# Routing the first batch's mixture of experts through gathered row blocks, beside a dense second batch

## Chip, core and metric

One NeuronCore of a Trainium2 chip runs the whole layer in one launch. The metric is the device time of the launch in microseconds (us). Engines are named as in the profile: PE (matrix multiply) with its weight loads PEld, DVE (vector), ACT (activation), POOL (GpSimd), SP (issues most DMAs). Each has its own queue and works through it in order; semaphores order the queues among each other.

## Reference

Two batches of 1024 rows with 512 features: 16 tiles of 128 rows, tiles 0 to 7 the first batch, 8 to 15 the second. `sa` to `gb` are six modulation rows made from a conditioning vector.

```python
h = layernorm(x) * (1 + ca) + sa
q, k, v = elu(h@Wq.T)+1, elu(h@Wk.T)+1, h@Wv.T            # 16 heads of 32
kv = sum_t k[t] v[t];  z = 1 / (q . sum_t k[t] + 1e-6)     # linear attention, sums over one batch
x = x + ga * ((q kv z) @ Wo.T)
h = layernorm(x) * (1 + cb) + sb
combine = the two largest of softmax(h / |h| @ router_w), scaled to sum 1, zero elsewhere   # 8 experts
x = x + gb * sum_e combine[:, e] * (h @ Wa[e] @ Wb[e])     # rank 128
```

A tile's attention needs `kv` and the sum of `k` over its whole batch, so it can't begin before that batch's last tile is projected.

## Kernel before

Large products run as three passes of reduced precision: an operand is split into a rounded part `hi` (copied by ACT) and a rest `lo` (subtracted by DVE, or by POOL for `wa`), and hi*hi, hi*lo and lo*hi add up in one bank. A 512 by 512 product of a tile (`project`) is then 12 matmuls of 128x512.

**Stage 1, projections** (`tile`, tiles 0 to 15): PE does `times_k`, `times_v`, `transpose_h` of the next tile, `times_q`, `add_kv`. ACT takes exponentials and copies out of the banks, DVE normalises the next tile and finishes `k` and `q` (`phi_k`, `phi_q`), POOL takes the inverse square roots (`inverse_std`), adds up `k` (`add_k`) and splits `wa` (`split_wa`). After tile 7, and again after tile 15, PE sums `k` over the rows (`sum_k`) and forms M = kv times the gated Wo (`make_m`). `floor_gate` prepares one row of the output gates in four vector operations; tiles 5, 6, 9 and 10 do one each.

**Stage 2, attention and experts** (`step`, 16 times): for every tile of both batches all eight experts are computed and weighted (dense): `experts_up` (24 matmuls of 128x512 with 8 small ones for the router logits inside), `transpose_qz` for the tile after next, `attention` of the next tile (12), `experts_down` of the tile before (24), then `transpose_h` and `transpose_s`. On DVE: `top2`, `scale_up`, `add_attention`, `norm_2`, `gate_ffn`, `rest_of_hT`, `normalise_q`, `rest_of_s`. The loops `Fori` run steps 2 to 12; the rest is written out.

The order on every engine is written out by hand; nothing reorders it.

Of the kernel before, what the change touches and what calls it, by code (L numbers as in the profile page):

```python
# [20 lines left out]
ALU = mybir.AluOpType  # L21
# [6 lines left out]
P = 128  # L28
# [12 lines left out]
def adaln_block(nc, x, c_cols, wq, wk, wv, wo, router, wa, wb, wmod, out):  # L41
# [47 lines left out]
    m_hi = at("m_hi", [P, B, KC, C], F32R, U_AT)  # L89
    m_lo = at("m_lo", [P, B, KC, C], F32R, U_AT + B * KC * ROW)  # L90
    wa_hi = at("wa_hi", [P, KC, E * R], F32R, WA_AT)
    wa_lo = at("wa_lo", [P, KC, E * R], F32R, WA_AT + KC * NB * ROW)
# [3 lines left out]
    wb_raw = at("wb_raw", [P, E, C], F32, WQKV_AT + E * ROW)  # L96
    wa_raw = at("wa_raw", [P, KC, E * R], F32, WA_AT + KC * NB * ROW)
# [22 lines left out]
    qzT_hi, qzT_lo = stage("qzT_hi", 3, F32R), stage("qzT_lo", 4, F32R)  # L120
    s_sb = stage("s_sb", 7, rows=NB)
    q_ksum = at("q_ksum", [P, C], F32, MODS_AT + (SA * B + 0) * ROW)
    qz = at("qz", [P, C], F32, MODS_AT + (SA * B + 1) * ROW)
    square = at("square", [P, C], F32, MODS_AT + (GA * B + 0) * ROW)
    ffn = at("ffn", [P, C], F32, MODS_AT + (GA * B + 1) * ROW)
# [16 lines left out]
    router_2 = small("router_2", [P, KC, 2 * E], F32R)  # L142
# [5 lines left out]
    logits_T = small("logits_T", [2 * E, P])  # L148
# [4 lines left out]
    rstd = small("rstd", [P, 1])  # L153
    den = small("den", [P, H])
# [5 lines left out]
    logit_lo = small("logit_lo", [P, E])  # L160
# [6 lines left out]
    ratio_1 = small("ratio_1", [P, 1])  # L167
    weight = small("weight", [P, 2])
    combine_0 = small("combine_0", [P, E])
    combine_1 = small("combine_1", [P, E])  # L170
    combine = small("combine", [P, E])

    with ExitStack() as ctx:
# [3 lines left out]
        direct_ps = {CA: ksum_ps, SA: kv_ps}  # L177

        m_ps = [banks[6:8] + [q_ps, kv_ps], banks[6:8] + [k_ps, v_ps]]
        up_ps = banks[0:2]  # L180
        attn_ps, t_ps, ffn_ps, logit_ps = banks[2:6]
        sT_ps = banks[6:8]
        last_ps = [ffn_ps, attn_ps]

        def sem(name):
# [8 lines left out]
        x_again = sem("x_again")  # L194
# [13 lines left out]
        router_hi_ready, router_ready = sem("router_hi_ready"), sem("router_ready")  # L208
        wa_hi_ready, wa_ready = sem("wa_hi_ready"), sem("wa_ready")
        wb_hi_ready, wb_ready = sem("wb_hi_ready"), sem("wb_ready")  # L210

        bn_ready, stats_ready, var_ready, rstd_ready = (sem(s) for s in ("bn_ready", "stats_ready", "var_ready", "rstd_ready"))
        scaled_ready, h_ready = sem("scaled_ready"), sem("h_ready")
# [13 lines left out]
        sq_ready, sq_floored, norm_ready = sem("sq_ready"), sem("sq_floored"), sem("norm_ready")  # L227
        logit_T_mm, logits_T_ready = sem("logit_T_mm"), sem("logits_T_ready")
        logit_mm, logits_ready, top2_step, ratio_ready = (sem(s) for s in ("logit_mm", "logits_ready", "top2_step", "ratio_ready"))
        up_mm, s_ready, s_transposed = sem("up_mm"), sem("s_ready"), sem("s_transposed")  # L230
        sT_hi_ready, sT_lo_ready = sem("sT_hi_ready"), sem("sT_lo_ready")
        ffn_mm, ffn_ready, out_ready, last_out_ready = (sem(s) for s in ("ffn_mm", "ffn_ready", "out_ready", "last_out_ready"))

        sp_passed, pool_passed, dve_passed, act_passed, pe_passed = (
            sem(s) for s in ("sp_passed", "pool_passed", "dve_passed", "act_passed", "pe_passed"))
# [20 lines left out]
        LOGITS = 2 * P  # L256

        CONSTANTS = 7 + P // DH + E

        TOP2 = 10  # L260

# [3 lines left out]
        def _(sp):  # L265
# [24 lines left out]
            sp.dma_start(xq[:, TB:NT, :], x_t[:, TB:NT, :]).then_inc(x_in[3], 16)  # L290
            sp.wait_ge(m_mm, KC)
            load_wo(1)
            def reload_x(n):
                sp.wait_ge(qz_ready, n + 1)
                sp.dma_start(xq[:, n, :], x_t[:, n, :]).then_inc(x_again, 16)

                wait_apart(sp, sp_passed, x_again, 16 * (n + 1))

            def store(n):
                sp.wait_ge(out_ready, n + 1)  # L300
                sp.dma_start(out_t[:, n, :], xq[:, n, :]).then_inc(out_done, 16)

            reload_x(0)
            sp.wait_ge(q_mm, NT)
            sp.dma_start(wb_raw[:], wb.rearrange("e r c -> r e c")).then_inc(wb_in, 16)
            LAG = 4
            with sp.Fori(1, LAG) as n:
                reload_x(n)
            with sp.Fori(LAG, NT) as n:
                reload_x(n)  # L310
                store(n - LAG)
            with sp.Fori(NT - LAG, NT - 1) as n:
                store(n)
            for g in range(2):
                sp.wait_ge(last_out_ready, g + 1)
                half = cols(g, C // 2)
                sp.dma_start(out_t[:, NT - 1, half], xq[:, NT - 1, half]).then_inc(out_done, 16)
            sp.wait_ge(out_done, 16 * (NT + 1))

        @block.gpsimd  # L320
        def _(pool):
# [6 lines left out]

            def inverse_std(m):
# [5 lines left out]
                nc.gpsimd.tensor_tensor(rstd[:], var_eps[:], minus_half[:], ALU.pow).then_inc(rstd_ready, 1)  # L335

# [25 lines left out]
            for b in range(B):  # L362
# [924 lines left out]
```

## Time and profile before

| | |
|---|---|
| median of 3 runs | 460.8 us (460.11 to 460.85) |
| the profiled execution | 460.23 us, of which the span from first to last instruction is 458.5 us |
| matmuls | 2208, PE busy 442.1 us (96% of the span) |
| DVE, ACT, POOL busy | 334.7, 140.8, 118.1 us |
| granted PE clock | 0.999 over the span (2.4 GHz) |

The 1.7 us between the two times lie outside the span. PE's busy time is an upper figure: the ends of pipelined matmuls are modelled, so distances from start to start are the better measure of what a group costs.

### The profile page before, as it was taken

How to read it: one execution, taken by the hardware profiler on the slowest of the kernel's cores; microseconds unless marked ns; L12 is line 12 of the kernel's file. 1: busy time of each engine (PE TensorE's matmuls, PEld its weight loads, DVE VectorE, ACT ScalarE, POOL GpSimd, SP SyncE). 2: the span in 40 equal slices, each digit the busy share in tenths (PEclk: the TensorE clock that was granted, in tenths of full speed). 3: DMA queues.
4: the chain of work that ended last, by engine and by line, in shares of the span. 5: the costliest groups of instructions: out<-in, count | busy, mean ns of one | idle time of the engine just before them, and what ended most of it. 6: DMA issues, size and time to landing. Idle time of an engine off the chain costs nothing.

```text
span 458.5 us, 7284 instructions
## 1 busy us (share of the span) xinstructions
PE 442.1 (96%) x2208; PEld 354.9 (77%) x2208; DVE 334.7 (73%) x687; ACT 140.8 (31%) x301; POOL 118.1 (26%) x157
## 2 busy tenths in 40 slices
PE   5999998999999999998999999999999999999997
PEld 2677777887888888576788888888888888888886
DVE  7777888865794454989968778777786877885643
ACT  1745554244333334540221220221222122022010
POOL 0134444343344355110211220120121022012111
PEclk9999999999999999999999999999999999999999
DMA  7999000002000000500011001101101100110001
GB/s 289 384 386 395 14 0 0 1 0 91 2 1 0 0 0 23 206 1 24 26 44 46 23 23 46 45 1 46 46 2 44 46 23 23 46 47 24 1 23 47
DMA packets 14575, 28.52 MB, mean 62 GB/s; under 512 B 1120, under 2 KB 1376, under 8 KB 14560
## 3 DMA queue, kind: packets, MB, share of 16 engines
q1 hardware_dynamic: 14560, 28.34, 17.3%
q8 instruction: 8, 0.13, 0.1%
q14 instruction: 7, 0.06, 0.0%
HBM read 24.14 MB, written 4.19 MB: 62 GB/s over the span
## 4 chain that ended last, share of the span: by engine, by line
PE 84%; DVE 6%; POOL 4%; issue 2%; ACT 2%; DMA 1%; POOLq 0%; SPq 0%; DVEq 0%; ACTq 0%
PE bank L997 31%; PE bank L1126 7%; PE bank L1127 6%; PE bank L1143 6%; PE bank L1158 6%; PE bank L1152 6%; PE bank L1153 6%; PE bank L982 3%; PE bank L1183 3%; PE bank L1048 2%; PE bank L976 2%; PE bank L1080 2%; PE bank L1133 2%; PE bank L1105 1%; POOL var_eps L333 1%
## 5 line engine op out<-in xcount | busy, mean ns | idle before, releaser
L333 POOL TENSOR_SCALAR var_eps<-mean_var 128x1 f32<-128x1 f32 x32 | 16.4, 512 | 228.0 <-DVE mean_var L668 227.8
L997 PE MATMUL bank<-w_hi,hT_hi 128*128 128x512 f32 x192 | 55.6, 411 | 0.0
L1126 PE MATMUL bank<-wa_hi,hT_hi 128*128 128x512 f32 x128 | 54.1, 423 | 0.1
L997 PE MATMUL bank<-w_lo,hT_hi 128*128 128x512 f32 x192 | 51.7, 391 | 0.1
L997 PE MATMUL bank<-w_hi,hT_lo 128*128 128x512 f32 x192 | 51.5, 390 | 0.0
L1127 PE MATMUL bank<-wa_lo,hT_hi 128*128 128x512 f32 x128 | 50.1, 392 | 0.0
L1152 PE MATMUL bank<-wb_hi,sT_hi 128*128 128x512 f32 x112 | 43.6, 389 | 0.0
L1153 PE MATMUL bank<-wb_lo,sT_hi 128*128 128x512 f32 x112 | 43.6, 389 | 0.0
L997 PEld LDWEIGHTS bank<-w_lo,hT_hi 128*128 128x128 f32 x192 | 36.0, 188 | 8.4 <-DVE w_lo L686 0.5
L997 PEld LDWEIGHTS bank<-w_hi,hT_lo 128*128 128x128 f32 x192 | 36.0, 188 | 7.7
L682 DVE TENSOR_TENSOR hT_lo<-bank,hT_hi 128x512 fp32r<-128x512 f32 x32 | 22.1, 690 | 26.4 <-ACT hT_hi L443 26.4
L997 PEld LDWEIGHTS bank<-w_hi,hT_hi 128*128 128x128 f32 x192 | 33.9, 189 | 6.6 <-issue 1.4
L443 ACT ACTIVATE hT_hi<-bank 128x256 fp32r<-128x256 f32 x64 | 21.1, 381 | 56.6 <-PE bank L997 41.2
L677 DVE SCALAR_TENSOR_TENSOR h<-h,rstd,mods 128x512 f32<-128x512 f32 x32 | 25.0, 781 | 17.0 <-POOL rstd L335 15.3
L1143 PE MATMUL bank<-wa_hi,hT_lo 128*128 128x512 f32 x128 | 31.7, 389 | 0.0
L346 POOL TENSOR_TENSOR k_acc<-k_acc,k_sb 128x512 f32<-128x512 f32 x14 | 23.7, 1690 | 17.8 <-DVE k_sb L712 17.8
L537 ACT ACTIVATE square<-h 128x512 f32<-128x512 f32 x16 | 10.1, 632 | 58.9 <-DVE h L677 58.9
L1143 PEld LDWEIGHTS bank<-wa_hi,hT_lo 128*128 128x128 f32 x128 | 24.0, 188 | 5.0
L1158 PE MATMUL bank<-wb_hi,sT_lo 128*128 128x512 f32 x112 | 27.7, 389 | 0.0
L1126 PEld LDWEIGHTS bank<-wa_hi,hT_hi 128*128 128x128 f32 x128 | 24.0, 188 | 4.5 <-issue 0.5
L1127 PEld LDWEIGHTS bank<-wa_lo,hT_hi 128*128 128x128 f32 x128 | 24.2, 189 | 3.4
L673 DVE SCALAR_TENSOR_TENSOR h<-xq,mean_var,mods 128x512 f32<-128x512 f32 (+1 forms) x32 | 23.9, 748 | 2.1 <-ACT mods L435 1.4
(134 smaller groups left out, 847.7 us busy)
## 6 DMA issues: line engine op xcount, KB each, us to landing
xq<-x SPq DMA_DIRECT2D x18, 256.0 KB, 2.6
wmod_raw<-wmod SPq DMA_DIRECT2D x4, 1024.0 KB, 15.1
out<-xq SPq DMA_DIRECT2D x15, 256.0 KB, 2.0
wmod_raw<-wmod SPq DMA_DIRECT2D x4, 512.0 KB, 5.1
wo_f<-wo SPq DMA_DIRECT2D x2, 1024.0 KB, 10.5
wa_raw<-wa SPq DMA_DIRECT2D x1, 2048.0 KB, 17.4
xq<-x SPq DMA_DIRECT2D x1, 2048.0 KB, 20.0
wb_raw<-wb SPq DMA_DIRECT2D x1, 2048.0 KB, 9.2
```

Source lines behind the costliest of these rows:

```text
L346: nc.gpsimd.tensor_tensor(k_acc[:], k_acc[:], k_sb[:], ALU.add).then_inc(k_added, 1)
L443: nc.scalar.activation(hT_hi[:, cols(g, C // 2)], hT_ps[:, cols(g, C // 2)], ACT.Copy).then_inc(hT_hi_ready, 1)
L673: nc.vector.scalar_tensor_tensor(out=h[:], in0=src, scalar=mean_var[:, 0:1], in1=scale, op0=ALU.subtract, op1=ALU.mult).then_inc(scaled_re ...
L677: nc.vector.scalar_tensor_tensor(out=h[:], in0=h[:], scalar=rstd[:, 0:1], in1=shift, op0=ALU.mult, op1=ALU.add).then_inc(h_ready, 1)
L682: nc.vector.tensor_tensor(hT_lo[:], hT_ps[:], f32(hT_hi[:]), ALU.subtract).then_inc(hT_lo_ready, 1)
L997: last = mm(dst, part[:, cols(k)], w_of(k), start=(part is hi and w_of is w_hi_of and k == 0), stop=(part is passes[2][0] and w_of is pass ...
L1126: mm(up_ps[j][:], hT_hi[:, cols(k)], wa_hi[:, k, cols(j, C)], start=(k == 0), stop=False)
L1127: mm(up_ps[j][:], hT_hi[:, cols(k)], wa_lo[:, k, cols(j, C)], start=False, stop=False)
L1143: last = mm(up_ps[j][:], hT_lo[:, cols(k)], wa_hi[:, k, cols(j, C)], start=False, stop=(k == KC - 1))
L1152: mm(ffn_ps[:], sT_hi[:, e, :], wb_hi[:, e, :], start=(e == 0), stop=False)
L1153: mm(ffn_ps[:], sT_hi[:, e, :], wb_lo[:, e, :], start=False, stop=False)
L1158: last = mm(ffn_ps[:], sT_lo[:, e, :], wb_hi[:, e, :], start=False, stop=(e == E - 1))
```

## The change

The first batch's eight dense expert steps are replaced. Its attention (tile i) moves into the projections of the second batch (tile i + 9): each of the eight new `step(i)` also normalises the result, routes its rows with a single-pass 32-bit product (`route`, `choose`), gives every row a slot in one of eight per-expert lists (`positions`, `find_slots`), and writes row, weight and target to a table in device memory (`scatter_rows`), and the normalised rows themselves (`store_rows`). When the eight tiles are done, `make_tables` turns the counts into 23 blocks of 128 rows, each of one expert. Between the pieces of the dense steps 9 to 14 of the second batch, the blocks are worked off: POOL gathers a block's rows by an indirect DMA, PE transposes it (4), multiplies by the expert's `Wa` in 32 bit (4 products of 128x128) and by its `Wb` in three passes (3 matmuls of 128x512), DVE weights and gates the result, POOL scatters it to `parts`. PE, ACT and SP read a block's expert or first row from memory into a register (`value_load`). At the end the two parts of every row are loaded back (4 MB) and added (`finish`). The steps of stage 2 are written out, without `Fori`. Also, one `floor_gate` moves from tile 9 to tile 6 and one from tile 10 to tile 8, and `Wb` and `Wa` are loaded at other points.

The diff, cut to its core:

```diff
+        SLOTS = {9: ((), (), (), (0,)), 10: ((1,), (2, 3), (4,), (5,)), 11: ((6,), (7, 8), (9,), (10,)),
+                 12: ((11,), (12, 13), (14,), (15,)), 13: ((16,), (17, 18), (19,), (20,)), 14: ((21,), (22,), (), ())}
...
+            def gather_block(s):
...
+                pool.wait_ge(meta_in[s % MBLK], rounds(s, MBLK))
+                if s >= XBLK:
+                    pool.wait_ge(xT_mm, s - XBLK + 1)
+                nc.gpsimd.indirect_dma_start(
+                    out=x_blk[:, s % XBLK, :], out_offset=None, in_=h_rows[:, :],
...
+            def block_slot(s):
+
+                if s + 3 < BLOCKS:
+                    gather_block(s + 3)
+                if s >= 1:
+                    scatter_block(s - 1)
...
+            def step(i):
...
+                square_rows(i)
+                store_rows(i)
+                if t + 1 < NT:
+                    split_hT(t + 1, (q_mm, t + 1))
+                copy_h2T(i)
+                if t < NT:
+                    phi_parts_q(t)
...
-            tile(TB - 3, 0, gate=0)
-            tile(TB - 2, 0, gate=1)
+            tile(TB - 3, 0, gates=(0,))
+            tile(TB - 2, 0, gates=(1, 2))
...
             phi_k(TB)
-            rest_of_hT(TB + 1)
-            phi_q(TB)
...
+            floor_gate_row(3)
...
+            def block_slot(s):
+
+                rest_of_up(s)
+                if s >= 1:
+                    gate_y(s - 1)
+
+            def finish(n):
+
+                dve.wait_ge(part_in[n // 2], 64)
+                nc.vector.tensor_tensor(xq[:, n, :], xq[:, n, :], part[n][0][:], ALU.add).then_inc(half_added, 1)
+                dve.wait_ge(half_added, n + 1)
+                nc.vector.tensor_tensor(xq[:, n, :], xq[:, n, :], part[n][1][:], ALU.add).then_inc(out_ready, 1)
...
+            def step(i):
+                t = i + TB + 1
+                if t <= NT:
+                    phi_q(t - 1)
+                if t + 1 < NT:
+                    statistics(t + 1, xq[:, t + 1, :])
+                if i + 1 == TB:
+                    mask_kv(1)
+                    dve.wait_ge(ksum_ready, B)
+                normalise_q(i + 1)
+                if i >= 1:
+                    choose(i - 1)
+                if t < NT:
+                    phi_k(t)
+                if t + 1 < NT:
+                    modulate(t + 1, xq[:, t + 1, :], mods[:, CA, 1, :], mods[:, SA, 1, :])
+                add_attention(i)
+                statistics_2(i)
+                rest_of_qz(i + 1)
+                modulate_2(i)
+                if i >= 1 and i < TB - 1:
+                    end_rows(i - 1)
+                    find_slots(i - 1)
+                if t == NT - 2:
+                    gate_wo(1)
+                if i == TB - 1:
+                    rest_of_m(1)
+                    end_rows(i - 1)
+                    find_slots(i - 1)
+                if t + 1 < NT:
+                    rest_of_hT(t + 1)
...
             dve.wait_ge(ksum_ready, 1)
+            dve.wait_ge(wo_gated, 1)
             normalise_q(0)
...
+            for n in range(TG // 2):
+                finish(n)
+            dve.wait_ge(ffn_added, TB - 1)
...
+            for n in range(TG // 2, TG):
+                finish(n)
...
+            def transpose_block(s):
+
+                pe.wait_ge(blk_in[s % XBLK], rounds(s, XBLK))
+                wait(pe, xT_ready, s)
...
+            def block_up(s):
+
+                pe.wait_ge(wa_copied, s + 1)
+                pe.wait_ge(xT_ready, s + 1)
+                wait(pe, up_ready, s)
...
+            def expert_of(s):
+
+                return pe.value_load(blk_expert[0:1, s:s + 1], min_val=0, max_val=E - 1)
...
+                if s + 1 < BLOCKS:
+                    transpose_block(s + 1)
+                pe.wait_ge(logits_ready, i + 1)
+                block_up(s)
+                if s >= 1:
+                    block_down(s - 1, expert.pop(s - 1))
+                expert[s] = expert_of(s)
...
             def transpose_s(i):
...
+                done = blocks_before(i + 1)
+                if done:
+                    pe.wait_ge(xT_ready, min(done + 1, BLOCKS))
+                    wait(pe, y_ready, BLOCKS if done == BLOCKS else done - 1)
...
+            def step(i):
+                t = i + TB + 1
+                if t < NT:
+                    times_k(t)
+                if t == NT - 1:
+                    sum_k(1)
+                attention(i)
...
+                    transpose_qz(i + 1)
...
+                    positions(i - 1)
+                if t < NT:
+                    times_v(t)
+                    if t + 1 < NT:
+                        transpose_h(t + 1)
+                    times_q(t)
+                if i == TB - 1:
+                    make_m(1)
+                transpose_h2(i)
+                if t < NT:
+                    add_kv(t, t - TB)
+                if i < TB - 1:
+                    route(i)
...
+            times_v(TB)
+            transpose_h(TB + 1)
+            transpose_qz(0)
+            times_q(TB)
+            add_kv(TB, 0)
```

In `dense_step(i)` the four entries of `SLOTS[i]` stand, on PE, after `transpose_qz`, after `attention`, between the two halves of `experts_down`, and after it; the other engines have them at the matching places.

## Rows read from the trace of the kernel before

**Rows 1.** The page: PE's busy time, and the chain that ended last.

```profile
PE 442.1 (96%) x2208; PEld 354.9 (77%) x2208; DVE 334.7 (73%) x687; ACT 140.8 (31%) x301; POOL 118.1 (26%) x157
PE 84%; DVE 6%; POOL 4%; issue 2%; ACT 2%; DMA 1%; POOLq 0%; SPq 0%; DVEq 0%; ACTq 0%
```

**Rows 2.** Chain in order of time, the same piece of two dense steps (start, length).

```profile
245.33 1.82 PE bank L1143 x8
261.67 1.82 PE bank L1143 x8
```

**Rows 3.** Timeline of PE over one projection tile, and the next tile's start.

```profile
116.20 1.17 PE L997 MATMUL bank<-w_hi,hT_hi 128*128 128x512 f32 x4
...
121.74 0.60 PE L982 MATMUL bank<-ident,h 128*128 128x128 f32 x4
122.10 1.17 PE L997 MATMUL bank<-w_hi,hT_hi 128*128 128x512 f32 x4
...
124.94 1.05 PE L1048 MATMUL bank<-k_sb,v_sb 128*128 128x128 f32 x8
125.74 0.48 PE L997 MATMUL bank<-w_hi,hT_hi 128*128 128x512 f32 x1
```

**Rows 4.** Timeline, all engines: the first and last of floor_gate's four; vector beside POOL.

```profile
77.28 1.27 POOL L346 TENSOR_TENSOR k_acc<-k_acc,k_sb 128x512 f32<-128x512 f32 x1
77.41 1.68 DVE L677 SCALAR_TENSOR_TENSOR h<-h,rstd,mods 128x512 f32<-128x512 f32 x1 [0.83 <-POOL rstd L335]
...
79.62 0.41 DVE L654 TENSOR_SCALAR gate_sign<-mods 128x512 f32<-128x512 f32 x1
...
82.23 0.69 DVE L660 SCALAR_TENSOR_TENSOR mods<-mods,gate_sign 128x512 f32<-128x512 f32 x1
```

**Rows 5.** Timeline of DVE: statistics, wait for POOL, modulate, phi_k of tile 8.

```profile
104.63 0.69 DVE L665 BATCH_NORM_STATS2 bn<-xq 128x6 f32<-128x512 f32 x1
105.35 0.18 DVE L668 BATCH_NORM_AGGREGATE mean_var<-bn 128x2 f32<-128x6 f32 x1
...
107.16 0.75 DVE L677 SCALAR_TENSOR_TENSOR h<-h,rstd,mods 128x512 f32<-128x512 f32 x1 [0.84 <-POOL rstd L335]
...
110.89 0.68 DVE L712 SCALAR_TENSOR_TENSOR k_sb<-exp_k,relu_k 128x512 f32<-128x512 f32 x1
```

**Rows 6.** Timeline, all engines, around the end of the projections; normalise_q is five operations from 184.16.

```profile
182.44 0.60 ACT L469 ACTIVATE exp_q<-bank 128x512 f32<-128x512 f32 x1 [2.10 <-PE bank L997]
...
183.56 0.69 DVE L717 SCALAR_TENSOR_TENSOR xq<-exp_q,relu_q 128x512 f32<-128x512 f32 x1 [2.49 <-ACT relu_q L470]
...
184.16 0.69 DVE L792 TENSOR_TENSOR q_ksum<-xq,mods 128x512 f32<-128x512 f32 x1
...
186.71 0.68 DVE L747 TENSOR_TENSOR kv_sb<-bank,head_mask 128x512 f32<-128x512 f32 x1
```

**Rows 7.** Timeline of PE: the first matmul of `experts_up` in steps 0, 1 and 2.

```profile
194.76 0.47 PE L1126 MATMUL bank<-wa_hi,hT_hi 128*128 128x512 f32 x1
...
203.71 0.47 PE L1126 MATMUL bank<-wa_hi,hT_hi 128*128 128x512 f32 x1
...
224.18 0.48 PE L1126 MATMUL bank<-wa_hi,hT_hi 128*128 128x512 f32 x1
```

**Rows 8.** The line of `project`, by operation: register work of PE's queue in steps 2 to 12.

```profile
L997 PEldq FUSED_REGOPS  x44: 46/49/111, 228.1 to 392.2; - x44
```

**Rows 9.** Timeline of PEld: first weight loads of attention in step 2.

```profile
230.97 0.77 PEld L997 LDWEIGHTS bank<-m_hi,qzT_hi 128*128 128x128 f32 x4
```

**Rows 10.** DMA issues: line, KB each, median us to landing.

```profile
xq<-x SPq DMA_DIRECT2D x18, 256.0 KB, 2.6
...
wb_raw<-wb SPq DMA_DIRECT2D x1, 2048.0 KB, 9.2
```

**Rows 11.** Timeline of DVE: rest_of_s of the last tile, and the last operation.

```profile
449.32 1.29 DVE L871 TENSOR_TENSOR sT_lo<-bank,sT_hi 128x512 fp32r<-128x512 f32 x2 [0.37 <-ACT sT_hi L556]
...
455.91 0.42 DVE L949 TENSOR_TENSOR xq<-xq,ffn 128x256 f32<-128x256 f32 x1
```

More of the change, by code:

```diff
@@ L899, in step @@
-                if has_third:
+                    between = [lambda: rest_of_qz(i + 2)] if i + 2 < NT else []
+                    norm_2(i + 1, between + [lambda s=s: block_slot(s) for s in b])
+                for s in c:
+                    block_slot(s)
+                gate_ffn(i - 1)
+                for s in d:
+                    block_slot(s)
+                if i + 1 < NT:
+                    rest_of_hT(dense(i + 1))
+                if i == LAST_STEP:
+                    gate_y(BLOCKS - 1)
@@ L900, in step @@
+                if i + 3 < NT:
                     normalise_q(i + 3)
@@ L920, in _ @@
-            scale_up(0)
-            rest_of_hT(NT + 1)
-            dve.wait_ge(ksum_ready, B)
-            normalise_q(2)
-            rest_of_s(0)
+            dve.wait_ge(route_consts, ROUTE_CONSTS)
+            for i in range(TG):
+                step(i)
+            normalise_q(TG + 1)
+            add_attention(TG)
+            norm_2(TG, (lambda: rest_of_qz(TG + 1), lambda: choose(TG - 1)))
+            end_rows(TG - 1)
+            find_slots(TG - 1)
+            rest_of_hT(dense(TG))
@@ L925, in _ @@
+            make_tables()
+            add_attention(TG + 1)
+            norm_2(TG + 1)
+            top2(TG)
+            scale_up(TG)
+            rest_of_hT(dense(TG + 1))
+            normalise_q(TG + 2)
+            rest_of_s(TG)
             rest_of_wb(0)
-            top2(1)
-            rest_of_qz(2)
+            top2(TG + 1)
+            rest_of_qz(TG + 2)
             rest_of_wb(1)
-            normalise_q(3)
-            add_attention(2)
-            norm_2(2)
-            rest_of_qz(3)
@@ L933, in _ @@
-            scale_up(1)
-            gate_ffn(0)
-            rest_of_hT(NT + 2)
-            normalise_q(4)
-            rest_of_s(1)
-            with dve.Fori(2, NT - 3) as i:
-                step(i, True, True, True, True)
-            for i in range(NT - 3, NT):
-                step(i, True, i + 1 < NT, i + 2 < NT, i + 3 < NT)
-            wait(dve, out_ready, NT - 1)
+            normalise_q(TG + 3)
+            add_attention(TG + 2)
+            norm_2(TG + 2)
+            rest_of_qz(TG + 3)
@@ new lines, in _ @@
+            transpose_h(TB + 1)
+            transpose_qz(0)
+            times_q(TB)
+            add_kv(TB, 0)
+            pe.wait_ge(router_in, 16)
+            pe.wait_ge(route_consts, ROUTE_CONSTS)
+            for i in range(TG):
+                step(i)
+            attention(TG)
+            route(TG - 1)
+            transpose_qz(TG + 1, (qzT_lo_ready, TG + 1))
+            positions(TG - 1)
+            pe.wait_ge(qzT_lo_ready, TG + 2)
+            transpose_h(dense(TG))
+            attention(TG + 1)
@@ new lines, in _ @@
+            totals()
+            pe.wait_ge(router_ready, 2)
+            pe.wait_ge(wa_ready, 2 * TB)
+            experts_up(TG)
+            transpose_h(dense(TG + 1))
+            transpose_s(TG)
+            experts_up(TG + 1, midway=lambda: transpose_qz(TG + 2, (hT_lo_ready, dense(TG + 1) + 1)))
+            attention(TG + 2)
+            first_experts_down(lambda: transpose_qz(TG + 3, (qzT_lo_ready, TG + 3)))
+            for s in SLOTS[TG + 1][3]:
+                block_slot(s, TG + 1)
```

924 lines of the change are left out of this document (663 added, 261 removed).

## The prediction, made before the changed kernel was seen running

> **What bounds the kernel now.** I read the page first: PE is busy for 96% of the span, and the chain that ended last is 84% PE with nothing else above 6% [rows 1]. Then that chain in order of time: the same piece of work recurs every 261.67 - 245.33 = 16.34 us [rows 2], the length of one dense step. Then the timelines of PE and DVE, to price single pieces by distance from start to start: in stage 1 a tile takes 125.74 - 116.20 = 9.54 us, two products of 512x512 (24 matmuls) 5.54, four transposes 0.36, and add_kv, eight half-products in 32 bit, 0.80 [rows 3]. So a matmul of 128x512 costs 0.23 us, a product 2.77. PE is the bound in both stages; DVE works for 73% of the span [rows 1] and waits in between. What the reader should look for is whether that stays so when work leaves PE and DVE gets more.
>
> **Removed.** Eight dense steps: 8 x 16.34 = **-130.7 us** [rows 2]. Their attention comes back below.
>
> **The start, tiles 6 to 8.** Tile 6 gets a second floor_gate. Its four operations take 82.92 - 79.62 = 3.3 us [rows 4]. DVE's work in such a tile is some 8.4 us (phi_q and phi_k 0.6 each, statistics 0.95, modulate with its wait 2.3, rest_of_hT 0.7, one gate 3.3) [rows 4 to 6]; with 11.7 it outlasts PE's 9.54 by 2.2, and times_k(7) waits for hT_lo. Bounds 0 and 3.3; I take 2.0. In tile 8, transpose_qz(0) stands in PE's queue before times_q(8). PE is there at about 112.6; DVE ends phi_k at 111.6 [rows 5], then does a gate (3.3) and normalise_q (186.71 - 184.16 = 2.55) [rows 4, 6]: 117.4. PE waits 4.9, everything behind it too, and the transposes add 0.3. Together +7.2: times_k(9) starts at 123.4, not 116.2. POOL's new constants (some fifteen short operations) end before that, unless they take 0.6 us each.
>
> **Steps 0 to 5.** PE: four products 11.1, three sets of transposes 1.1, add_kv 0.8, route and positions (12 half-products at 0.1 or less) 0.8, together 13.8 us per step [rows 3]. DVE's order decides more. From phi_q to the end of modulate_2: phi_q 0.6, statistics 0.95, normalise_q 2.55, choose 1.25 (a small operation, like the aggregate, is 0.18 long), phi_k 0.6, modulate 1.45, add_attention 0.7, bn_stats 0.72; then the way over POOL from the aggregate to the second half of modulate_2, 107.16 - 105.35 = 1.81, and that half, 0.75 [rows 5, 6]. POOL's add_k falls on modulate: there such an operation took 1.68 instead of 0.75 us [rows 4], +0.9; split_wa touches modulate_2, +0.3. Sum 12.6. Then the loop closes over ACT: behind the normalised rows stand square_rows (0.7), the issue of store_rows (0 to 0.6, I take 0.35), split_hT (0.6), copy_h2T (0.5), and only then phi_parts_q, from which DVE's phi_q starts 183.56 - 182.44 = 1.1 later [rows 6], with the transposes' latency hidden under the square: 3.4. A step is **16.0 us**, PE idle for two of them. Bounds: 13.8 (PE alone) and 17.2 (a second POOL pass stretches DVE by 0.9, and the store's issue costs 0.6). Step 0 has no choose and starts 1.8 after times_k(9): modulate_2(0) ends at 136.5; five steps on, modulate_2(5) at 216.5.
>
> **Steps 6 and 7 and the passage.** From modulate_2(5), in us: end_rows, find_slots, gate_wo(1) (four passes, 2.3) and rest_of_hT delay phi_q(14) to 4.3; phi_k(15) ends at 9.4. sum_k(1) now stands before attention(6) and waits for POOL's add_k(15), 1.3 [rows 4]: attention(6) runs from 11.2 to 13.95, times_q(15) ends at 20.05, phi_q(15) starts at 22.45. DVE alone then sets the pace: to the end of modulate_2(7) 31.5, rest_of_m(1) 34.0, end_rows and find_slots 35.4, normalise_q(9) 37.95, add_attention(8), statistics, rest_of_qz, choose(7), modulate 43.0. transpose_h, attention(9): experts_up(8) starts at 46.4, that is at 262.9. Before, the first one starts at 194.76 [rows 7]. With the start included: (262.9 - 194.76) = **+68.1 us**.
>
> **First dense steps.** make_tables (13 small dependent operations, 3.3) and its wait for totals stand before norm_2(9) and top2(8); scale_up(8) ends 11.7 after experts_up(8) starts, the next experts_up 12.6 after it, instead of 203.71 - 194.76 = 8.95 [rows 7]: **+3.7**. The rest to step 10, 20.5 before [rows 7], gets block 0 with the first transposes and a copy in the way: **+2.5**.
>
> **Blocks.** On PE: transposes 0.36, four products in 32 bit 0.8 (as add_kv), three matmuls 0.69, 0.1 for the change of kind: 1.95; 22 of them **+42.9**. Waits: in the pair of each step the second block_up needs rest_of_up of the first, which DVE reaches only after add_attention, statistics and rest_of_qz (0.8 us late); transpose_s waits for gate_y of the last block but one, behind gate_ffn and a rest_of_up (0.55). Four steps 5.4, step 14 with its last gate_y 1.4: **+6.8**. Five blocks make a step of 27.4 us; DVE and ACT have room in it, so gates, copies and splits of a block cost nothing; without that cover a block's DVE work (0.25 and 0.75) would be 23 us. Indirect DMAs: no row shows one. Below, a POOL pass of 1.27 [rows 4]; above, the 2.6 us in which 256 KB land [rows 10]. With ten of them and POOL's other 3 us, a step of 27.4 hides up to 2.4 each; I take 1.3, cost 0. A gathered block lands some 1.5 us before PE wants it.
>
> **Register loads on PE.** No row shows a value_load. Below: 0; above: a round trip like the 2.6 us of a DMA [rows 10], 60 us for 23. What hides it: PE's queue did its register work for attention at 228.1, the weights it feeds were loaded at 230.97 [rows 8, 9]; the queue runs 2.9 us ahead of the array. Only in the pair, after the late waits, is that lead short: **+2** in all.
>
> The Trainium skill, page "DMA: Bandwidth & Descriptors", section "Latency and other measured facts", gives a register load (tensor_load) a floor of about 600 ns; nothing in this trace shows it. Hidden it changes nothing; bare it would be 23 x 0.6 = 13.8 us, an estimate from that page, and the sum 12 higher.
>
> **Tail.** After the last rest_of_s (449.32) DVE does finish for four tiles, two dependent passes of 0.7 each, then the last halves, then four more: 449.32 + 1.2 + 5.6 + 1.75 + 5.5 = 463.3 against 456.3 before [rows 11], **+7.2** with the larger last store. The 4 MB of parts take about twice the 9.2 us of 2 MB [rows 10], and have some 20 us.
>
> **Sum.** -130.7 + 68.1 + 3.7 + 2.5 + 42.9 + 6.8 + 2 + 7.2 = +2.5. Span 458.5 + 2.5 = 461.0, run 462.7; the median of the runs is 0.6 above the profiled one: **463 us**.
>
> **Rivals.** *PE sets steps 1 to 5* (ends on the other side): if the loop over ACT and POOL is shorter than I make it, PE's 13.8 with small waits gives 14.2 per step, 9 us less: **454**. For it: every size but that loop is a row; against it: each link has a row too. It decides from 15.5 us per step downwards.
>
> *POOL is the bound in the block steps.* Ten indirect DMAs of 2.6 us and 3 us of other work are 29 us, 1.6 above a step, four times: **470**; it decides from 2.4 us each. DVE's passes that hold POOL up ([rows 4] show the reverse) speak for it, POOL's idle 74% [rows 1] against it. The Trainium skill, page "SBUF — State Buffer", section "A bandwidth-pool intuition that's wrong (but worth ruling out)", has a POOL DMA of 0.6 us take 3.1 beside a vector copy, since POOL can't write the descriptors meanwhile; at that, an estimate from the page, a step is 34 us and the run 489; no row shows such a DMA.
>
> *PE's register loads lie bare.* If PE has to drain before a load, each shows some of a round trip of 2.6 us [rows 10]; at a third of it 23 loads are 20 us, 18 more than counted: **481**. From 0.4 us bare each the run is above the forecast's 470. Against it stands the lead of 2.9 us [rows 8, 9].
>
> **Chances.** The forecast 0.50 (457 to 470), PE-set steps 0.27 (448 to 459), POOL-bound 0.13 (467 to 480 and above), bare loads 0.10. Runs of this kernel differ by 0.2%, 0.9 us, about what a measurement can tell from no change: 459.9 to 461.7 is the same. Of the forecast's half, 0.09 lies below, 0.10 within, 0.31 above. Faster 0.27 + 0.09 = 0.36, same 0.10, slower 0.31 + 0.13 + 0.10 = 0.54. Range 450 to 480; some 0.1 is left out at either side.
>
> **What would show it.** times_k(9) near 123 with PE idle before transpose_qz(0); steps of 16 us with PE idle before transpose_h2 and DVE idle before phi_q, released by ACT; experts_up(8) near 263; block steps near 27.4; DVE as the last engine with finish behind the final tile. Wrong would make me: steps of 14 us; indirect DMAs that keep POOL busy or make PE wait for blk_in; idle PE behind each block whose releaser is PE's own queue.

## The result, and the profile after

The changed kernel takes 466.96 us (median of 4 runs, 466.77 to 467.25), the kernel before 460.59 (4 runs, 460.11 to 460.85): a ratio of 1.0142, 95% interval 1.0127 to 1.0157. The change makes it 1.4% slower. The forecast was 463.0: the right side, inside the range, but of 6.4 us it had seen 2.2, and even the side was luck, as the part on the prediction shows.

The page of the changed kernel, against [rows 1]: PE's busy time, the granted clock in 40 slices of 11.6 us (tenths of full speed), and the chain that ended last.

```profile
PE 414.2 (89%) x2131; PEld 332.4 (71%) x2131; DVE 341.2 (73%) x738; ACT 161.1 (35%) x338; POOL 182.7 (39%) x225
...
PEclk9999999999799999999799788999999999999997
...
PE 45%; DVE 29%; issue 11%; ACT 7%; POOL 7%; DMA 1%; ACTq 0%; POOLq 0%; DVEq 0%; SPq 0%
```

PE lost 28 us of work, but the chain went from 84% PE to 45% PE and 29% DVE: waits came in. New as well is what the line PEclk shows. In the kernel before it read 9 in all 40 slices:

```profile
PEclk9999999999999999999999999999999999999999
```

Now it falls in slice 11, in slice 20 and in slices 23 to 25 (and in the last one, where PE has run out of work). The same in stretches (window, length, busy time of PE, PEld, DVE, ACT and POOL, then the granted clock, DMA share, GB/s):

```profile
116.00:128.00 12.00, 8.73 (x33) 7.25 (x34) 4.72 (x7) 2.13 (x5) 2.32 (x5) 0.72 0.36 122
128.00:140.00 12.00, 11.60 (x60) 9.25 (x59) 10.34 (x17) 3.52 (x9) 6.35 (x8) 1.00 0.11 36
140.00:214.00 74.00, 72.59 (x388) 60.28 (x387) 68.83 (x162) 24.27 (x57) 41.00 (x52) 1.00 0.17 35
214.00:230.00 16.00, 10.61 (x44) 7.41 (x43) 10.26 (x26) 4.41 (x10) 8.15 (x7) 0.81 0.20 35
...
257.00:265.00 8.00, 5.63 (x17) 4.78 (x18) 4.64 (x20) 3.27 (x6) 3.54 (x6) 0.57 0.19 24
265.00:280.00 15.00, 11.01 (x54) 8.66 (x53) 12.04 (x39) 3.16 (x9) 5.51 (x7) 0.84 0.16 38
```

0.57 is nearly the lower of the two levels, 1.2 GHz, over a whole stretch. The timeline of PE shows what stands ahead of each fall (start, length, work; in brackets the idle time before it and who ended it):

```profile
119.27 1.11 PE L1607 MATMUL bank<-ident,qz 128*128 128x128 f32 x4 [5.34 <-DVE qz L1141]
120.03 2.06 PE L1496 MATMUL bank<-w_hi,hT_hi 128*128 128x512 f32 x4
...
126.07 1.17 PE L1496 MATMUL bank<-w_hi,hT_hi 128*128 128x512 f32 x4
...
226.00 2.07 PE L1570 MATMUL bank<-k_acc,ones 128*128 128x512 f32 x2 [5.16 <-POOL k_acc L544]
227.08 2.69 PE L1496 MATMUL bank<-m_hi,qzT_hi 128*128 128x512 f32 x4
...
258.84 0.59 PE L1639 MATMUL bank<-own_sum,before_it 128*128 128x8 f32 x2 [2.71 <-DVE own_sum L1182]
...
261.12 2.06 PE L1496 MATMUL bank<-m_hi,qzT_hi 128*128 128x512 f32 x4
...
265.85 0.48 PE L1704 MATMUL bank<-wa_hi,hT_hi 128*128 128x512 f32 x1
...
277.17 1.97 PE L1768 MATMUL bank<-ident,s_sb 128*128 128x128 f32 x8 [3.28 <-DVE s_sb L1316]
278.79 0.78 PE L1704 MATMUL bank<-wa_hi,hT_hi 128*128 128x512 f32 x1
```

Behind the first and the third of these waits, four matmuls of a product take 2.06 us; at full speed they take 1.17 [rows 3], as again from 126.07 on. Behind the second they take 2.69, and behind the fourth eight transposes take 1.97; the first experiment below has 1.49 and 1.09 in these places, at full speed. PE's sum in the forecast had the waits, but every matmul behind them at full speed.

The steps of DVE: the second half of modulate_2 in steps 0, 1, 4 and 5, and behind the second of them the copy in end_rows. modulate_2 recurs every 15.16 us (15.5 once), where 16.0 was forecast.

```profile
137.75 0.98 DVE L1162 SCALAR_TENSOR_TENSOR rows<-rows,rstd,mods 128x512 f32<-128x512 f32 x1
152.90 0.98 DVE L1162 SCALAR_TENSOR_TENSOR rows<-rows,rstd,mods 128x512 f32<-128x512 f32 x1
...
153.87 1.18 DVE L1190 COPY meta<-token_no 128x4 uint32<-128x4 uint32 x1
...
198.75 0.98 DVE L1162 SCALAR_TENSOR_TENSOR rows<-rows,rstd,mods 128x512 f32<-128x512 f32 x1
213.91 0.98 DVE L1162 SCALAR_TENSOR_TENSOR rows<-rows,rstd,mods 128x512 f32<-128x512 f32 x1
```

Two block steps in the chain, against [rows 2]: 335.25 - 307.42 = 27.83 us where a dense step alone took 16.34.

```profile
307.42 1.85 PE bank L1724 x8
...
335.25 1.85 PE bank L1724 x8
```

And the end on DVE, against [rows 11]: from rest_of_s(15) to the end of the span 465.0 - 449.07 = 15.93 us, before 458.5 - 449.32 = 9.18. DVE now runs without a pause to the last finish.

```profile
449.07 1.29 DVE L1325 TENSOR_TENSOR sT_lo<-bank,sT_hi 128x512 fp32r<-128x512 f32 x2 [0.38 <-ACT sT_hi L831]
...
461.87 0.69 DVE L1267 TENSOR_TENSOR xq<-xq,part 128x512 f32<-128x512 f32 x1
```

The points that the forecast named (us from the span's start); the last column is the first experiment below:

| | forecast | changed kernel | with PE kept busy |
|---|---|---|---|
| times_k(9) starts | 123.4 | 126.07 | 123.36 |
| modulate_2(0) ends | 136.5 | 138.73 | 136.04 |
| modulate_2(5) ends | 216.5 | 214.89 | 212.20 |
| attention(6) starts | 227.7 | 227.08 | 223.91 |
| experts_up(8) starts | 262.9 | 265.85 | 258.87 |
| experts_up(9) starts | 275.5 | 278.79 | 271.04 |
| experts_up(10) starts | 298.5 | 302.55 | 294.83 |
| span ends | 461.0 | 465.0 | 457.4 |

From experts_up(10) to the end the changed kernel takes 162.45 us and the forecast had 162.5. The miss lies before that, in the start and between step 6 and experts_up(10).

### The profile page after: what moved, and what is told of

It reads as the page before. It is cut to its first block, busy times and chain, and to the rows that moved or that the text cites. A ratio compares the mean times of both kernels' runs of the same rounds, so it can differ in the third digit from the quotient of the medians.

```text
span 465.0 us, 6890 instructions
## 1 busy us (share of the span) xinstructions
PE 414.2 (89%) x2131; PEld 332.4 (71%) x2131; DVE 341.2 (73%) x738; ACT 161.1 (35%) x338; POOL 182.7 (39%) x225
## 4 chain that ended last, share of the span: by engine, by line
PE 45%; DVE 29%; issue 11%; ACT 7%; POOL 7%; DMA 1%; ACTq 0%; POOLq 0%; DVEq 0%; SPq 0%
PE bank L1496 12%; PE bank L1662 5%; PE bank L1704 3%; PE bank L1705 3%; PE bank L1733 2%; PE bank L1724 2%; PE bank L1739 2%; PE bank L1734 2%; DVE bn L999 2%; PE bank L1653 2%; POOL var_eps L523 2%; PE bank L1768 2%; DVE h L1018 2%; DVE den L1133 1%; ACT hT_hi L705 1%
## 5 line engine op out<-in xcount | busy, mean ns | idle before, releaser
L621 POOL DMA_INDIRECT parts<-y_blk,meta_blk x23 | 23.4, 1019 | 58.8 <-DVE y_blk L1252 53.4
L1704 PE MATMUL bank<-wa_hi,hT_hi 128*128 128x512 f32 x64 | 28.2, 440 | 0.3 <-ACT hT_hi L705 0.3
L613 POOL DMA_INDIRECT x_blk<-h_rows,meta_blk x23 | 25.3, 1099 | 5.5 <-issue 4.1
L1705 PE MATMUL bank<-wa_lo,hT_hi 128*128 128x512 f32 x64 | 25.9, 405 | 0.0
L1662 PE MATMUL bank<-xT_blk,wa_blk 128*128 128x128 f32 x184 | 24.6, 277 | 1.1 <-ACT wa_blk L851 1.1
L790 ACT ACTIVATE qzT_hi<-bank 128x512 fp32r<-128x512 f32 x16 | 9.6, 598 | 42.2 <-PE bank L1607 33.6
L1662 PEld LDWEIGHTS bank<-xT_blk,wa_blk 128*128 128x128 f32 x184 | 22.4, 192 | 2.0 <-issue 1.9
L1152 DVE TENSOR_TENSOR xq<-xq,bank 128x512 f32<-128x512 f32 x16 | 10.9, 680 | 17.5 <-PE bank L1496 17.5
L602 POOL DMA_INDIRECT slots<-meta,slot x16 | 19.4, 1212 | 8.7 <-DVE slot L1206 4.6
L1058 DVE SCALAR_TENSOR_TENSOR xq<-exp_q,relu_q 128x512 f32<-128x512 f32 (+1 forms) x16 | 14.5, 906 | 10.4 <-ACT relu_q L732 10.4
```

The costliest lines, as they stand in the source:

```text
L602: nc.gpsimd.indirect_dma_start(out=slots[:, :], out_offset=bass.IndirectOffsetOnAxis(ap=slot[:, n % ROWS, k:k + 1], axis=0), in_=meta[:, n ...
L613: nc.gpsimd.indirect_dma_start(out=x_blk[:, s % XBLK, :], out_offset=None, in_=h_rows[:, :], in_offset=bass.IndirectOffsetOnAxis(ap=meta_b ...
L621: nc.gpsimd.indirect_dma_start(out=parts[:, :], out_offset=bass.IndirectOffsetOnAxis(ap=meta_blk[:, s, 0:1].bitcast(U32), axis=0), in_=y_b ...
L1662: last = mm(up_ps, wa_blk[:, s % WBLK, cols(k)], xT_blk[s % 2][:, cols(k)], start=(k == 0), stop=(k == KC - 1))
L1704: mm(all_up_ps[j][:], hT_hi[:, cols(k)], wa_hi[:, k, cols(j, C)], start=(k == 0), stop=False)
L1705: mm(all_up_ps[j][:], hT_hi[:, cols(k)], wa_lo[:, k, cols(j, C)], start=False, stop=False)
```

## The experiments

**PE kept busy while it waits (e1).** Is it the clock, or do the waits themselves and DVE set these stretches? Constant weights and matmuls that nobody reads fill PE's idle time; no wait is removed.

```diff
+            def pad(dst, w_of, count):
+                for c in range(count):
+                    mm(dst[:], ones_r[:], w_of(c % KC), start=(c == 0), stop=(c == count - 1))
...
+            pe.wait_ge(q_parts, TB)
+            pe.wait_ge(m_ready, KC)
+            pad(q_ps, lambda k: w_hi[:, Q, k, :], 22)
             transpose_qz(0)
             times_q(TB)
...
                 if t == NT - 1:
+                    pe.wait_ge(v_ready, t)
+                    pad(v_ps, lambda k: w_hi[:, V, k, :], 22)
                     sum_k(1)
...
+            pad(ffn_ps, lambda k: m_hi[1][:, k, :], 11)
             positions(TG - 1)
...
+            pad(ffn_ps, lambda k: m_hi[1][:, k, :], 13)
             transpose_s(TG)
```

> Nothing is moved. PE only gets extra matmuls of 128x512 with a constant weight into banks that nobody reads, in four places where it stood idle in the changed kernel: 22 before transpose_qz(0), 22 before sum_k(1), 11 before positions(7), 13 before transpose_s(8). The waits themselves stay. Theory A (the forecast lacked the price of idle time on the clock: after PE has stood still the granted clock falls to 1.2 GHz and what follows runs at half speed): the granted clock of 116:128, 214:230 and 257:280 is near 1.00 instead of 0.72, 0.81 and 0.57 to 0.84; times_q(8) takes 2.8 instead of 5.1 us, so times_k(9) starts near 123.8 instead of 126.07; attention(6) and attention(9) take 2.75 instead of 4.9 and 4.6; the whole is 4 to 8 us shorter, about 461. Theory B (DVE's late work sets these stretches, and PE's slower matmuls lie beside it): the whole stays within 1 us of 467, whatever the clock. Theory C (the clock falls in these stretches for another reason than PE's standing still): the clock stays low there in spite of the extra matmuls.

460.04 us (10 runs), a ratio to the kernel before of 0.9994 (0.9982 to 1.0006): 68 useless matmuls make the changed kernel 6.9 us faster. The same windows of this kernel, in which its work stands 3 to 7 us earlier:

```profile
116.00:128.00 12.00, 11.65 (x57) 9.52 (x56) 7.25 (x12) 3.21 (x7) 3.59 (x6) 1.00 0.36 124
...
214.00:230.00 16.00, 15.75 (x73) 12.38 (x74) 10.27 (x23) 3.35 (x7) 6.66 (x7) 1.00 0.18 18
...
257.00:265.00 8.00, 8.00 (x43) 6.32 (x42) 5.67 (x18) 2.52 (x4) 3.45 (x6) 1.00 0.01 2
```

And its timeline of PE at the start, and at attention(6):

```profile
113.60 5.26 PE L1457 MATMUL bank<-w_hi,ones_r 128*128 128x512 f32 x22
119.20 0.66 PE L1611 MATMUL bank<-ident,qz 128*128 128x128 f32 x4 [0.35 <-DVE qz L1141]
119.61 1.17 PE L1500 MATMUL bank<-w_hi,hT_hi 128*128 128x512 f32 x4
...
123.36 1.17 PE L1500 MATMUL bank<-w_hi,hT_hi 128*128 128x512 f32 x4
...
223.91 1.49 PE L1500 MATMUL bank<-m_hi,qzT_hi 128*128 128x512 f32 x4
```

transpose_qz(0) still starts at 119.2, so what it waits for comes no earlier; but times_q(8) is over in 2.85 us instead of 5.1, and everything after follows. Theory A holds, B (DVE sets the time anyway) and C (another reason for the low clock) fall. By the table's columns the clock cost 2.7 us at the start, 2.2 around sum_k(1) (phi_q(15) starts 4.9 earlier in all), 2.1 in attention(9) and its neighbours, 0.8 at experts_up(9): 465.0 - 457.4 = 7.6 of the span.

**The start in another order (e2).**

```diff
-            transpose_qz(0)
+            pe.wait_ge(m_ready, KC)
             times_q(TB)
             add_kv(TB, 0)
+            transpose_qz(0)
...
-            split_qz(0)
             phi_parts_q(TB)
+            split_qz(0)
```

> One edit at the start: on PE transpose_qz(0) stands behind times_q(8) and add_kv(8) instead of before them (on ACT split_qz(0) behind phi_parts_q(8) accordingly). Theory A: the wait for normalise_q(0) is covered by 3.7 us of work, the clock has no reason to fall, times_k(9) starts near 119.8 instead of 126.07, modulate_2(0) ends near 132.5 instead of 138.73, and the run is 5.5 to 6.5 us shorter, about 461. Theory B (DVE, with floor_gate and normalise_q ahead of rest_of_hT(9), sets step 0): times_k(9) moves by no more than 3 and the run by no more than 3, to 464 or above.

461.15 us (10 runs), ratio 1.0011 (0.9999 to 1.0022). times_k(9) starts at 119.51, modulate_2(0) ends at 132.10, experts_up(10) starts 5.95 earlier than in the changed kernel.

```profile
119.10 0.66 PE L1607 MATMUL bank<-ident,qz 128*128 128x128 f32 x4 [1.70 <-DVE qz L1141]
119.51 1.17 PE L1496 MATMUL bank<-w_hi,hT_hi 128*128 128x512 f32 x4
```

The transposes come no earlier: it is DVE that they wait for. But 3.9 us of PE's work now stand ahead of it, and after the remaining 1.70 us the matmuls run at full speed. Theory A holds.

**sum_k(1) later (e3).**

```diff
                 if t < NT:
                     times_k(t)
-                if t == NT - 1:
-                    sum_k(1)
                 attention(i)
...
+                    if t == NT - 1:
+                        sum_k(1)
                     times_q(t)
...
-                if t == NT - 1:
-                    sum_k_out(1)
                 split_qz(i + 1)
...
                     copy_v(t)
+                if t == NT - 1:
+                    sum_k_out(1)
```

> One edit in step 6: sum_k(1) stands between times_v(15) and times_q(15) instead of before attention(6) (on ACT sum_k_out(1) behind copy_v(15) accordingly). Theory A: the 5.2 us in which PE waits for add_k(15) go, and with them the low clock of attention(6): attention(6) starts near 220.6 instead of 227.1 and takes 2.75 instead of 4.9; phi_q(15) starts 6 to 8 us earlier (near 233.5 instead of 240.6); experts_up(8) and the end follow by 5 to 7: about 461. Theory B (DVE's work between phi_k(15) and experts_up(8) sets the passage): experts_up(8) moves by less than 2.5, the run is 464.5 or above.

459.93 us (10 runs, 457.7 to 462.3, a wider spread than in the other kernels), ratio 0.9994 (0.9971 to 1.0017). attention(6) starts at 219.72 and takes 2.73 us, phi_q(15) starts at 232.25 instead of 240.58. In the changed kernel:

```profile
240.58 0.69 DVE L1058 SCALAR_TENSOR_TENSOR xq<-exp_q,relu_q 128x512 f32<-128x512 f32 x1 [2.46 <-ACT relu_q L732]
```

And here:

```profile
219.72 1.07 PE L1496 MATMUL bank<-m_hi,qzT_hi 128*128 128x512 f32 x4
...
222.45 0.60 PE L1607 MATMUL bank<-ident,qz 128*128 128x128 f32 x4
...
232.25 0.69 DVE L1058 SCALAR_TENSOR_TENSOR xq<-exp_q,relu_q 128x512 f32<-128x512 f32 x1 [2.73 <-ACT relu_q L732]
```

Of these 8.3 us, 1.0 was there before the edit begins (modulate_2(5) ends 1.0 earlier, since the clock came back sooner at the start in this execution); the edit gives 7.4. Filling this wait (e1) gave back 2.2: so 2.2 of this place is the clock and some 5 the wait itself, which held up DVE as well. Theory A holds.

**make_tables later (e4).**

```diff
-            make_tables()
+            count_rows()
             add_attention(TG + 1)
...
             rest_of_s(TG)
+            make_tables()
             rest_of_wb(0)
```

(`count_rows` is the first operation of make_tables.)

> One edit in the passage: of make_tables only its first operation stays where it was, the other twelve (3.1 us) stand behind rest_of_s(8). Theory A: norm_2(9) and top2(8) start 3.2 earlier, transpose_s(8) stands near 274 instead of 277.17 with almost no idle time before it, the clock stays up, experts_up(9) starts near 274.9 instead of 278.79; some 3 us of this are asked for again on DVE before experts_up(10), so experts_up(10) comes 1 to 4 earlier than 302.55: the run is 1 to 4 shorter, about 464.5. Theory B (DVE is the only bound from experts_up(8) to experts_up(10), the order of its work doesn't matter): experts_up(10) and the run stay within 0.7 of what they were.

466.72 us (4 runs), ratio 1.0124 (1.0105 to 1.0144): no gain. experts_up(9) does start at 274.52, 4.3 earlier (0.4 of it was there at experts_up(8)), and the clock of 265:280 is 1.00; but experts_up(10) starts at 302.32, 0.2 earlier. The timeline of PE shows where it was given back:

```profile
273.67 1.10 PE L1773 MATMUL bank<-ident,s_sb 128*128 128x128 f32 x8 [1.16 <-DVE s_sb L1320]
274.52 0.47 PE L1709 MATMUL bank<-wa_hi,hT_hi 128*128 128x512 f32 x1
...
286.53 1.20 PE L1501 MATMUL bank<-m_hi,qzT_lo 128*128 128x512 f32 x4 [3.11 <-DVE qzT_lo L1147]
```

DVE reaches rest_of_qz(10) 3.1 us too late for attention(10). So far as this order goes, DVE is the bound between experts_up(8) and experts_up(10), and moving make_tables is worth nothing: theory B. That DVE is the only bound there isn't shown: the lower clock only moved as well (0.92 in 280:302, where the changed kernel has 0.96), and e1, which kept it up, made the same stretch 0.7 shorter with DVE's order as it was.

**Without PE's register loads (e5).**

```diff
-                return pe.value_load(blk_expert[0:1, s:s + 1], min_val=0, max_val=E - 1)
+                return s % E
```

> PE's 23 register loads are left out: a block's Wb is taken from the expert with the number s modulo 8, a constant of the program, instead of the expert read from memory (so the blocks multiply by the Wb of another expert; work and order on every engine stay). Theory A (the loads lie behind the lead of PE's queue): the run stays within 1 of 467.0, the five block steps at 27.8 each. Theory B (the forecast's term of +2, or bare loads): 465 or, bare at a third of a round trip, about 449; a block step then shrinks by 0.3 or by 4.

466.65 us (4 runs), ratio 1.012 (1.0095 to 1.0144). The block steps, read at the last part of experts_up, take 334.89 - 307.14 = 27.75 us instead of 27.83: five loads cost 0.08 us, hardly more than such steps differ among themselves (27.80 to 27.85 in the changed kernel).

```profile
307.14 2.01 PE L1724 MATMUL bank<-wa_hi,hT_lo 128*128 128x512 f32 x8
...
334.89 1.98 PE L1724 MATMUL bank<-wa_hi,hT_lo 128*128 128x512 f32 x8
```

The loads are all but free, as theory A has it; the +2 of the forecast is 0.4 at most (23 loads at 0.08 for five; the medians of the runs are 0.3 apart). That it is the lead of PE's queue that hides them is argued and not shown.

**Less work on PE in the steps (e6).**

```diff
+                if two:
+                    passes = [passes[0], passes[2]]
...
-                project_h(V, v_ps, w_lo_ready=(w_lo_ready, 2) if first else None).then_inc(v_mm, 1)
+                two = isinstance(i, int) and TB + 2 <= i <= TB + 6
+                project_h(V, v_ps, w_lo_ready=(w_lo_ready, 2) if first else None, two=two).then_inc(v_mm, 1)
```

> In steps 1 to 5 times_v (tiles 10 to 14) goes without its third pass, the one with the rest of Wv: four matmuls of 128x512 less on PE, 0.91 us per step (v is then less exact). Theory A (PE sets the steps): modulate_2 recurs every 14.3 to 14.5 us instead of 15.16, the run is 3 to 4 shorter. Theory B (DVE's order with the loop over ACT and POOL sets them): the period stays at 15.0 to 15.2 and PE's idle time per step grows from 0.23 to 0.9 or more; the run stays within 1.

One run, 466.92 us. modulate_2 recurs every 15.16 us as before; PE now waits 0.5 us for it in each step, and 0.24 for ACT as before. DVE sets the steps.

```profile
153.85 0.66 PE L1627 MATMUL bank<-ident,rows 128*128 128x128 f32 x4 [0.52 <-DVE rows L1162]
169.02 0.66 PE L1627 MATMUL bank<-ident,rows 128*128 128x128 f32 x4 [0.54 <-DVE rows L1162]
```

**Less beside DVE in the steps (e7).**

```diff
                 inverse_std_2(i)
-                if i + 1 < TB:
-                    split_wa(i + 1)
                 inverse_norm(i)
...
             inverse_std(dense(TG))
+            for t in range(1, TB):
+                split_wa(t)
             scatter_rows(TG - 1)
```

> POOL does split_wa(1) to split_wa(7) after step 7 instead of one in each step; nothing else is moved (experts_up(8) must wait for the last of them, so the passage gets longer: only the steps are to be read). In the steps DVE's second half of modulate_2 should fall from 0.98 to 0.75 and the copy in end_rows from 1.18 to 0.16. Theory A (PE sets the steps): the period of modulate_2 falls by no more than 0.25, to 14.9, all of PE's idle time. Theory B (DVE sets them): it falls by more than that if PE allows, and at the least to PE's 14.9; together with the run in which PE has less work this tells which of the two has the longer loop.

Only the steps are read here (the run, 470.02 us, has the longer passage in it). DVE's two stretched passes shrink as expected, and the period falls to 14.92 us, no further, though DVE now has 0.77 us of idle time before phi_q:

```profile
152.33 0.75 DVE L1162 SCALAR_TENSOR_TENSOR rows<-rows,rstd,mods 128x512 f32<-128x512 f32 x1
...
167.99 0.16 DVE L1190 COPY meta<-token_no 128x4 uint32<-128x4 uint32 x1
...
170.81 0.69 DVE L1058 SCALAR_TENSOR_TENSOR xq<-exp_q,relu_q 128x512 f32<-128x512 f32 x1 [0.77 <-ACT relu_q L732]
```

So DVE's loop is 15.16 long and PE's 14.92: two bounds 0.24 apart. Taking 0.9 us of work from PE buys nothing, taking 1.2 from DVE buys 0.24.

**The gains together, and a new end (e10 to e12).** e10 has the edits of e2 and e3, the padding of e1 in the passage, and a new order of the last passes: finish(0) and finish(1) in DVE's idle time before the last gate_ffn, finish(6) and finish(7) on POOL.

```diff
+                if i == NT - 1:
+                    finish(0)
+                    finish(1)
                 gate_ffn(i - 1)
...
+            for j in range(2):
+                n = TG - 2 + j
+                pool.wait_ge(part_in[n // 2], 64)
+                nc.gpsimd.tensor_tensor(xq[:, n, :], xq[:, n, :], part[n][0][:], ALU.add).then_inc(pool_half, 1)
...
```

> Four edits together: transpose_qz(0) behind times_q(8) and add_kv(8); sum_k(1) between times_v(15) and times_q(15); extra matmuls that nobody reads before positions(7) (11) and before transpose_s(8) (13); and a new end: finish(0) and finish(1) on DVE before the last gate_ffn, where DVE stood idle for 4.1 us, finish(6) and finish(7) on POOL. If the three places at which PE's clock fell are independent, the single gains add up: 5.9 at the start, 7.9 for sum_k(1), 2.9 in the passage; the end gives 4 to 5 (DVE's last pass near 457.3 instead of 462.6 on the same clock of the tail). Sum 20.7 to 21.7: a run of 445.8, 3.2% under the kernel before. If the gains overlap (DVE becomes the bound as soon as the waits go), 450 to 456.

450.84 us (5 runs), ratio 0.9809 (0.9789 to 0.9829). experts_up(10) starts at 285.76, 16.8 earlier; the single gains are 6.65 at modulate_2(5) (e2), 7.4 from there to phi_q(15) (e3) and 2.8 from there to experts_up(10) (e1), together 16.9. They do add up. The end did not give its 4 to 5: from rest_of_s(15) to the end it is 447.9 - 432.38 = 15.5 instead of 15.93. POOL's passes run beside DVE's, which take 0.43 and 0.69 us in the changed kernel, and stretch them:

```profile
436.69 1.07 DVE L1459 TENSOR_TENSOR xq<-xq,ffn 128x256 f32<-128x256 f32 x1
...
438.96 1.44 DVE L1459 TENSOR_TENSOR xq<-xq,ffn 128x256 f32<-128x256 f32 x1
440.32 1.74 DVE L1275 TENSOR_TENSOR xq<-xq,part 128x512 f32<-128x512 f32 x1
```

Two further kernels settle this: e11 lets SP store tiles 6 and 7 before 4 and 5, e12 leaves POOL out of it and puts finish(4) between the two last halves.

> The kernel with the four edits, and SP stores tiles 6 and 7 (finished by POOL) before tiles 4 and 5. In the kernel with the four edits the last store ended 3.8 us after DVE's last pass instead of 2.4, because two finished tiles stood behind tile 5 in SP's queue. Theory A (SP's order ate a part of the end): from rest_of_s(15) to the end of the span 14.2 instead of 15.5 us, the run 1.3 shorter, 449.5. Theory B (the last transfers themselves are the bound): no change.

> The kernel with the four edits, but POOL finishes no tile: DVE does finish(0) and finish(1) in its idle time before the last gate_ffn, finish(2) and finish(3) after rest_of_s(15), finish(4) between the two last halves, finish(5) to finish(7) at the end. Theory A (POOL's passes beside DVE's ate the gain: 1.07, 1.44 and 1.74 us for passes of 0.42 and 0.69): DVE's last pass ends 10.9 us after rest_of_s(15) starts instead of 11.7, the span 13.3 after it, the run is 2 shorter than with POOL, 448.6. Theory B (DVE's six tiles in a row are the longer way): the end is the same or later than with POOL's help, 450.8 or more.

e11: 449.06 us (4 runs), ratio 0.9755 (0.9739 to 0.9772), the end 447.9 - 433.60 = 14.3. e12: 448.62 us (4 runs), ratio 0.9743 (0.9727 to 0.9759), the end 447.1 - 433.68 = 13.4. Both theories A hold: read from rest_of_s(15) to the end, SP's order was worth 1.2 us, and DVE alone is 0.9 faster than with POOL's help. Of the second step the runs show less: the medians are 0.4 apart and the two intervals overlap. e12 is 2.6% under the kernel before and about 3.9% under the changed one.

## Why the prediction was off

**The step that failed** is the +68.1 for the start, the steps and the passage up to experts_up(8); it measured 265.85 - 194.76 = 71.1. It held two errors of opposite sign: it put what a wait does to the speed of PE's matmuls behind it at nothing, which cost 7.0, and it made DVE's steps too long, by 4.2 in all.

- *Waits priced by their length alone.* "PE waits 4.9, everything behind it too, and the transposes add 0.3. Together +7.2": the wait was 5.3, but the start came to +9.9, because transpose_qz(0) and most of times_q(8) ran at the lower clock (5.1 us instead of 2.85 for times_q(8); add_kv(8), 0.92 long, was back at full speed). "attention(6) runs from 11.2 to 13.95": it started 12.2 after modulate_2(5) and took 4.9 us instead of 2.75. attention(9) likewise. Shown by e1: +7.0 to experts_up(8), +7.6 in all.
- *Steps of 16.0 us.* They took 15.16 (five of them 3.8 us less than forecast, step 0 0.4). The 12.6 from phi_q to the end of modulate_2 is 12.4; the way back over ACT is 2.8 instead of 3.4 (the parts that the forecast lists for it, 0.7, 0.35, 0.6, 0.5 and 1.1, add up to 3.25). The issue of store_rows, counted with 0.35, lies beside ACT's own work in the trace (0.33 from 153.92, square_rows from 153.91), and ACT's passes follow each other faster than their lengths add up: from square_rows to the first pass of phi_parts_q 1.64 us, for passes of 2.06.

With the clock kept up, the rest of the forecast stands within a few tenths: times_k(9) at 123.36 (123.4 forecast), from modulate_2(5) to experts_up(8) 46.7 (46.4), to experts_up(10) 36.0 (35.6), to the end 162.6 (162.5). So the sum goes 461.0 - 4.0 (steps and step 0, against 0.3 of the passage) + 0.4 = 457.4, and + 7.6 for the clock = 465.0. Without the clock's share the change would have been no slower than the kernel before (e1). So the right side was luck: with steps as long as they were measured, the forecast's own sum gives 463 - 4.2 = about 459, below the kernel before. The 123.4 for times_k(9) was met in part by luck too: tile 6 cost 0.85 less than priced, and DVE had q for transpose_qz(0) some 0.6 later.

The Trainium skill, page "TensorE: Matmul & The Clock Gate", section "Why this matters for your kernels", warns that too long an idle gap of PE between matmuls puts the array back to half its rate. The windows above agree: 0.72 behind 5.34 us of idle time, 1.00 once it is filled. The forecast listed that gap and did not ask this of it.

**Tile 6** with its second floor_gate cost 103.99 - 102.84 = 1.15 at times_k(8) instead of 2.0. **First dense steps**, +3.7: 278.79 - 265.85 = 12.94 against 12.6; the rest to step 10, +2.5: 302.55 - 278.79 = 23.76, which is 3.3 above the 20.5 of before. **Blocks**, 1.95 each: 2.0; the block step 27.83 against 27.4. **Tail**, +7.2: 15.93 - 9.18 = 6.75. That the 162.45 us from experts_up(10) on meet the forecast is luck: four steps of five blocks are together 1.7 longer than priced, the loads 1.6 or more cheaper, the tail 0.45 shorter.

**Rivals.** *PE sets the steps*: by e6 it does not, but it stands 0.24 behind. Its own work is 14.9 per step, not 13.8; route and positions alone are 1.3 instead of 0.8. *POOL is the bound in the block steps*: no. The gathers take 1.10 us each, the scatters 1.02, and POOL is busy for 55.4 of the 128 us from 302 to 430. The Trainium skill, page "SBUF — State Buffer", section "A bandwidth-pool intuition that's wrong (but worth ruling out)", has a POOL DMA take 3.1 us beside a vector copy; no run here shows this, as DVE copies no rows in the block steps. Beside the vector work that it does there, no gather held POOL for more than 1.32 us and no scatter for more than 1.09. These are the groups by line:

```profile
L621 POOL DMA_INDIRECT parts<-y_blk,meta_blk x23 | 23.4, 1019 | 58.8 <-DVE y_blk L1252 53.4 <-issue 5.4
L613 POOL DMA_INDIRECT x_blk<-h_rows,meta_blk x23 | 25.3, 1099 | 5.5 <-issue 4.1 <-DVE y_blk L1252 1.2
```

*Bare register loads*: no (e5).

## What to carry to other kernels

When an edit brings waits onto an engine that had none, price each by its length and, on PE, by the slow matmuls that can follow it, here 2 to 3 us behind a wait of 5. Ask what could stand ahead of the wait in the same queue: two edits of PE's order were worth 14 us here, and where nothing was moved, matmuls that nobody reads gave back 2.8. Where two engines' loops are nearly equally long, relieving either one alone buys at most their difference.

## What the hardware showed beyond that

PE is busy for 89% of the span and still lost 7.6 us to the lower clock, which filling four waits gave back; idle time of 1.70 us (e2) cost nothing in the same place where 5.34 cost 2.7. The length of a wait alone doesn't tell its price: behind the 3.11 us of e4 four matmuls take 1.20 us, at full speed, where behind the 2.71 and 0.52 us before attention(9) of the changed kernel they take 2.06. A gather of 128 rows by an indirect DMA costs POOL 1.1 us, less than add_k, a pass of 1.73 us on average. Five register loads in PE's queue cost 0.08 us.
